# Opening layer norms of linear attention and perceiver folded into the preceding stage's closing norm, and a fourth bank for the context products

## The diff under test

`variances` and `Tail` take a further argument. With `following` set, a tail also forms the reciprocal root for both norms in one, var(1 + eps) + eps^2 to the power -0.5, normalises the sum with it into a tile of its own ahead of X, transposes that tile instead of X, and ACT applies gain and shift in its copy to XT. The mixture's tail does so for linear attention, and linear attention's for the perceiver. Both stages drop their opening norm and project from XT. The copies of the packed weights and biases move to ACT's program in the mixture. In the perceiver the context's products go to bank 3, q and k of two tiles share one bank (banks 0 and 1), v of all four tiles goes to bank 2, and PE's order becomes: projections of lane 0, context transposes, projections of lane 1, context products.

```diff
@@ variances
+            if twice:
+                dve.tensor_scalar(st[i - 2][0:n_rows, 0:tiles, 10], variance, 1.0 + EPS, EPS * EPS, ALU.mult,
+                                  ALU.add).then_inc(S["tail_var2"], 1)
@@ Tail.scalar
+                if self.following is not None:
+                    gain, shift = self.following[1:]
+                    act.activation(io.XT[j], io.ps[j][:, self.bank_x, 0:self.width], ACT.Identity, bias=shift, scale=gain)
+                else:
+                    act.activation(io.XT[j], io.ps[j][:, self.bank_x, 0:self.width], ACT.Copy)
@@ Tail.tensor
-                pe.wait_ge(S["tail_x"], j + 1)
+                pe.wait_ge(S["tail_x" if self.following is None else "tail_xn"], j + 1)
                 for t in range(io.nt):
+                    x = io.X[j][:, t, :] if self.following is None else self.following[0][j][:, t, :]
+                    ins = pe.transpose(io.ps[j][:, self.bank_x, t * P:(t + 1) * P], x, k.w["ident"])
@@ Tail.vector
+        if self.following is not None:
+            for j in io.L:
+                dve.wait_ge(S["tail_rs2"], j + 1)
+                for t in range(io.nt):
+                    ins = dve.tensor_scalar(self.following[0][j][:, t, :], self.Y[j][:, t, :],
+                                            self.st[j][:, t, 6:7], self.st[j][:, t, 11:12], ALU.subtract, ALU.mult)
+                ins.then_inc(S["tail_xn"], 1)
         for j in io.L:
             dve.wait_ge(S["ln_rs"], self.base + j + 1)
...
@@ Tail.gpsimd
+        if self.following is not None:
+            for j in self.io.L:
+                pool.wait_ge(self.S["tail_var2"], j + 1)
+                pool.tensor_tensor(self.st[j][:, :, 11], self.st[j][:, :, 10], self.k.half[:, 0:self.io.nt],
+                                   ALU.pow).then_inc(self.S["tail_rs2"], 1)
         pool_layernorm(self.k, pool, self.S, self.st, self.io.L, tiles=self.io.nt, base=self.base)
@@ l1_mixture
+        tail = Tail(k, S, st, served, following=(xn, w["ln1_w"], w["ln1_b"]), ...)
@@ l1_mixture, scalar
+                for a, packed in enumerate((w["qkv2"], w["bqkv2"])):
+                    act.activation(k.by_place[:, a, 0:D], packed[:, 0:D], ACT.Copy)
+                    for b in (1, 2):
+                        act.activation(k.by_place[:, a, b * D:(b + 1) * D].rearrange("p (d h) -> p d h", d=DH),
+                                       packed[:, b * D:(b + 1) * D].rearrange("p (h d) -> p d h", d=DH), ACT.Copy)
                 act.wait_ge(S["less"], 1)
@@ l2_linear_attention
+        z2 = [z[j][:, :, 0:D] for j in L]
+        tail = Tail(k, S, st, io, base=2, following=(z2, w["ln_l_g"], w["ln_l_b"]), bank=2, ...)
@@ l2_linear_attention, tensor
-                pe.wait_ge(S["by_place"], 2)
-                for j in L:
-                    pe.wait_ge(S["n1"], j + 1)
-                    for t in range(NT):
-                        ins = pe.transpose(ps[j][:, 0, t * P:(t + 1) * P], xn[j][:, t, :], w["ident"])
-                    ins.then_inc(S["n1_ps"], 1)
                 for j in L:
-                    pe.wait_ge(S["n1T"], j + 1)
                     for t in range(NT):
-                        ins = pe.matmul(ps[j][:, t, 0:3 * D], xnT[j][:, t * P:(t + 1) * P], weights[:, :],
+                        ins = pe.matmul(ps[j][:, t, 0:3 * D], XT[j][:, t * P:(t + 1) * P], weights[:, :],
                                         start=True, stop=True)
@@ l2_linear_attention, vector; its ACT copies and POOL powers of this norm go too
-                vector_layernorm(dve, c, S, lambda j, t: X[j][:, t, :], lambda j, t: xn[j][:, t, :], st, "n1", L)
@@ l2_perceiver, tensor
-                for j in L:
-                    pe.wait_ge(S["n"], j + 1)
-                    for t in range(NT):
-                        ins = pe.transpose(ps[j][:, 1, t * P:(t + 1) * P], xn[j][:, t, :], w["ident"])
-                    ins.then_inc(S["n_ps"], 1)
...
+                def project(j):
+                    for t in range(NT):
+                        x = XT[j][:, t * P:(t + 1) * P]
+                        pe.matmul(ps[j][:, t // 2, (t % 2) * 2 * D:(t % 2 + 1) * 2 * D], x, w["xqkv2"][:, 0:2 * D],
+                                  start=True, stop=True)
+                        ins = pe.matmul(ps[j][:, 2, t * D:(t + 1) * D], x, w["xqkv2"][:, 2 * D:3 * D], start=True, stop=True)
+                    ins.then_inc(S["qkv_ps"], 1)
+
+                project(0)
                 for j in L:
                     pe.wait_ge(S["cn"], j + 1)
+                    pe.transpose(ps[j][0:CD, 3, 0:CTX], cn[j][:, :],
+                                 w["ident"][0:CTX, 0:CTX]).then_inc(S["cn_ps"], 1)
+                project(1)
                 for j in L:
                     pe.wait_ge(S["cnT"], j + 1)
+                    pe.matmul(ps[j][0:CTX, 3, 0:2 * D], cnT[j][:, :], w["xkv2"], start=True, stop=True).then_inc(S["ckv_ps"], 1)
-                for j in L:
-                    pe.wait_ge(S["nT"], j + 1)
-                    pe.wait_ge(S["ckv"], j + 1)
-                    for t in range(NT):
-                        ins = pe.matmul(ps[j][:, t, 0:3 * D], xnT[j][:, t * P:(t + 1) * P], w["xqkv2"],
-                                        start=True, stop=True)
-                    ins.then_inc(S["qkv_ps"], 1)
@@ l2_perceiver, scalar
-                    act.activation(sq[j][:, :, :], ps[j][:, :, 0:2 * D], ACT.Square).then_inc(S["sq"], 1)
+                    act.activation(sq[j][:, :, :], both(j), ACT.Square).then_inc(S["sq"], 1)
@@ l2_perceiver, vector
-                variances(dve, c, S, lambda j, t: X[j][:, t, :], st, P, NT, L)
                 variances(dve, c, S, lambda j, t: k.ctx[j][:, :], ctx_st, CTX, 1, L)
-                normalise(dve, S, lambda j, t: X[j][:, t, :], lambda j, t: xn[j][:, t, :], st, "n", L)
                 normalise(dve, S, lambda j, t: k.ctx[j][:, :], lambda j, t: cn[j][:, :], ctx_st, "cn", L, n_rows=CTX,
```

More of the change, by code:

```diff
@@ L240, with variances @@
 LN_SIGNALS = " ln_var ln_rs"
-def variances(dve, c, S, src, st, n_rows, tiles, L, eps=None, first=None):
+def variances(dve, c, S, src, st, n_rows, tiles, L, eps=None, first=None, twice=False):
     def stats(j):
@@ L300, in pool_layernorm @@
                            k.half[0:n_rows, 0:tiles], ALU.pow).then_inc(S["ln_rs"], 1)
+TWICE_SIGNALS = " tail_var2 tail_rs2 tail_xn tail_xn_ps"
 TAIL_SIGNALS = " tail_bias tail_yT_sb tail_y tail_x tail_xT"
@@ L313, in __init__ @@
                  bank_x=2, x_factor=1.0, y_scale=None, y_at=("tail_y", 1, 0), tile_scale=None, ready_from=0,
-                 turned=True, in_sbuf=False, row=None, y_sb=None):
+                 turned=True, in_sbuf=False, row=None, y_sb=None, following=None):
+        self.following = following
         self.k, self.S, self.st, self.io, self.base, self.via = k, S, st, io, base, via
@@ L341, in scalar @@
                 act.wait_ge(S["tail_xT"], j + 1)
-                act.activation(io.XT[j], io.ps[j][:, self.bank_x, 0:self.width], ACT.Copy)
+                if self.following is not None:
[3 more added lines that the diff above has]
+                    act.activation(io.XT[j], io.ps[j][:, self.bank_x, 0:self.width], ACT.Copy)
     def tensor(self, pe):
@@ L355, in tensor @@
             for j in io.L:
-                pe.wait_ge(S["tail_x"], j + 1)
+                pe.wait_ge(S["tail_x" if self.following is None else "tail_xn"], j + 1)
                 for t in range(io.nt):
-                    ins = pe.transpose(io.ps[j][:, self.bank_x, t * P:(t + 1) * P], io.X[j][:, t, :],
-                                       k.w["ident"])
+                    x = io.X[j][:, t, :] if self.following is None else self.following[0][j][:, t, :]
+                    ins = pe.transpose(io.ps[j][:, self.bank_x, t * P:(t + 1) * P], x, k.w["ident"])
                 ins.then_inc(S["tail_xT"], 1)
@@ L389, in add @@
             return c.mark(ins)
-        variances(dve, c, S, lambda j, t: self.Y[j][:, t, :], self.st, P, io.nt, io.L, first=add)
+        variances(dve, c, S, lambda j, t: self.Y[j][:, t, :], self.st, P, io.nt, io.L, first=add,
+                  twice=self.following is not None)
+        if self.following is not None:
[5 more added lines that the diff above has]
+                ins.then_inc(S["tail_xn"], 1)
         for j in io.L:
@@ L2264, in l1_mixture @@
     S = k.signals("logits less exp masks cum disp taken xin h_ps h eo_ps eo gates gd gd2 ct_ps ct y_tile step"
-                  + LN_SIGNALS + TAIL_SIGNALS)
+                  + LN_SIGNALS + TAIL_SIGNALS + TWICE_SIGNALS)
     bank = lambda n: k.psum[:, n, :]
     with k.scratch():
-        st = [k.tmp(f"stats{j}", [P, NT, 10]) for j in L]
+        st = [k.tmp(f"stats{j}", [P, NT, 12]) for j in L]
         p = k.tmp("p", [P, NBR, E]); wk = k.tmp("wk", [P, NBR, E])
@@ L2285, in l1_mixture @@
         ct = room[0:CAP, NL * E * D:NL * E * D + 2 * E * P].rearrange("p (a n) -> p a n", a=2)
```

(75 more changed lines are left out.)

## The program it belongs to

```python
def _layernorm(x, axis=-1, eps=1e-05):
    m = jnp.mean(x, axis=axis, keepdims=True)
    v = jnp.var(x, axis=axis, keepdims=True)
    return (x - m) / jnp.sqrt(v + eps)
...
x = _layernorm(x + _L1_ffn_ref(x, ...), axis=-1)       # mixture of experts
x = _layernorm(x + _L2_attn_ref(x, ...), axis=-1)      # linear attention; opens with layer_norm(x) * ln1_w + ln1_b
x = _layernorm(x + _L2_xattn_ref(ctx_768, x, ...), axis=-1)
# perceiver; opens with layernorm(latents) * ln_l_g + ln_l_b and a layernorm of the context,
# then q, k, v of the latents, k, v of the context, and an RMS norm of q and k
```

## Baseline

| what | value |
|---|---|
| time, median of 3 runs | 910.19 us (908.61 to 912.43) |
| profiled execution, its own time | 911.1 us |
| span of the profiled execution, slowest core | 909.3 us (cores 902.3 to 909.3) |
| mean granted TensorE clock, by core | 0.827 to 0.835 |
| PE busy | 676.5 us (74%) |
| DVE busy | 531.5 us (58%) |
| ACT busy | 319.7 us (35%) |
| POOL busy | 289.4 us (32%) |

### Profiler output for the unedited kernel

The page is one execution under the profiler, slowest core; times in us unless marked ns, Lnnn a source line. Parts: engine busy times, 40 slices in busy tenths (PEclk is TensorE's granted clock), DMA queues, the critical chain, the costliest instruction groups (busy, mean ns, idle before and its releaser), DMA issues. The chain is left out here.

```text
span 909.3 us, 11134 instructions; the slowest of 8 cores (902.3 to 909.3 us)
## 1 busy us (share of the span) xinstructions
PE 676.5 (74%) x3732; PEld 482.6 (53%) x3732; DVE 531.5 (58%) x1541; ACT 319.7 (35%) x734; POOL 289.4 (32%) x329
## 2 busy tenths in 40 slices
PE   3689997697758769998399655275797598489772
PEld 2565543585647745554379534253586466247541
DVE  1866442455598968885451379737544556482444
ACT  2444443342331238775012330032542122225332
POOL 2950100211275226553090149415000335300120
PEclk9878999699878879999589865585899599599675
DMA  8203000000000024000000050003200020100000
GB/s 233 71 0 81 13 1 0 2 1 0 1 0 1 2 90 153 1 1 1 0 1 1 1 185 0 0 1 108 30 1 1 16 64 30 30 1 2 1 0 7
DMA packets 14141, 25.74 MB, mean 28 GB/s; under 512 B 2964, under 2 KB 11060, under 8 KB 13060
## 3 DMA queue, kind: packets, MB, share of 16 engines
q1 hardware_dynamic: 13348, 23.50, 8.9%
q0 software_dynamic: 736, 1.53, 0.5%
HBM read 20.23 MB, written 2.68 MB: 25 GB/s over the span
## 5 line engine op out<-in xcount | busy, mean ns | idle before, releaser
L299 POOL TENSOR_TENSOR stats<-stats,minus_half 128x4 f32<-128x4 f32 (+2 forms) x45 | 43.3, 979 | 298.0 <-DVE stats L273 193.1
L2238 POOL TENSOR_TENSOR prob<-prob,inv 128x385 f32<-128x385 f32 (+1 forms) x48 | 41.8, 872 | 45.2 <-DVE inv L2218 45.1
L1201 DVE TENSOR_REDUCE nmax<-psum 128x4 f32<-128x308 f32 x64 | 28.8, 474 | 27.4 <-PE psum L1027 25.3
L2111 PE MATMUL psum<-QK,XT 128*128 128x385 f32 (+1 forms) x96 | 42.4, 532 | 1.8 <-POOL prob L2232 1.4
L1653 PE MATMUL psum<-h_parts,signs 128*128 128x512 f32 x160 | 40.0, 404 | 0.7 <-ACT XT L439 0.7
L2135 PE MATMUL psum<-pT,in_L2w 128*128 128x512 f32 (+1 forms) x80 | 40.4, 593 | 0.0
L1161 ACT ACTIVATE in_L2w<-psum 128x512 f32<-128x512 f32 (+1 forms) x48 | 28.0, 595 | 32.4 <-PE psum L1059 32.1
L2210 DVE TENSOR_REDUCE nmax<-psum 128x5 f32<-128x385 f32 (+1 forms) x48 | 27.8, 579 | 16.8 <-PE psum L2111 16.8
L1695 DVE SCALAR_TENSOR_TENSOR h_parts<-psum,h_parts 128x512 fp32r<-128x512 f32 x32 | 21.1, 686 | 24.5 <-ACT h_parts L1676 24.5
L1653 PEld LDWEIGHTS psum<-h_parts,signs 128*128 128x128 f32 x160 | 30.5, 193 | 8.0 <-ACT XT L439 1.0
L2121 PEld LDWEIGHTS psum<-in_const,prob 128*128 128x128 f32 x160 | 19.8, 141 | 23.9 <-issue 16.0
(11 more groups left out here) (634 smaller groups left out, 1941.8 us busy)
## 6 DMA issues: line engine op xcount, KB each, us to landing
in_L2w<-in_L2w_dram SPq DMA_DIRECT2D x2, 2048.0 KB, 12.4
query_parts<-q_half SPq DMA_DIRECT2D x32, 64.0 KB, 2.0
in_L1wi<-in_L1wi_dram SPq DMA_DIRECT2D x1, 2048.0 KB, 9.5
in_L1wo<-in_L1wo_dram SPq DMA_DIRECT2D x1, 2048.0 KB, 16.3
in_L1wi<-b_rows SPq DMA_DIRECT2D x1, 2048.0 KB, 9.2
in_L<-in_L_dram SPq DMA_DIRECT2D x1, 1988.0 KB, 11.2
in_L<-in_L_dram SPq DMA_DIRECT2D x1, 1280.0 KB, 18.9
in_L<-in_L_dram SPq DMA_DIRECT2D x1, 1028.0 KB, 13.9
```

What stands on the lines that cost most here:

```text
L299: pool.tensor_tensor(st[j][0:n_rows, 0:tiles, 9], st[j][0:n_rows, 0:tiles, 8], k.half[0:n_rows, 0:tiles], ALU.pow).then_inc(S["ln_rs"], 1)
L1201: dve.tensor_reduce(nmax[j % 2][:, t, HG * g:HG * g + HG], bank(n % 2)[:, 0:SC].rearrange("p (h n) -> p h n", n=CTX), AX.X, ALU.max, negat ...
L2111: pe.matmul(scored(u), XT[j][:, t * P:(t + 1) * P], QK[:, FIRST[hg]:FIRST[hg + 1], j, :], start=True, stop=True).then_inc(S["scores"], 1)
L2238: pool.tensor_tensor(prob[u % R], prob[u % R], rep(inv[u % R], 2, CTX), ALU.mult).then_inc(S["norm"], 1)
```

## Measured

Run time went down by 0.96%.

The changed kernel took 901.81 us in the median (901.10 to 902.59, 8 runs) against 910.52 us (8 runs of the kernel before on the same chip): the ratio is 0.9904, 95% interval 0.9893 to 0.9915, so 8.7 us less. In a later measurement it was 901.42 against 910.37 us, ratio 0.9896 (0.9864 to 0.9928).

What follows compares the result with a forecast made beforehand. The prediction took the latency of a serial chain of short steps on DVE, POOL, PE and ACT as the bound, no engine being full: 910.2 - 7.8 (linear attention) - 6.2 (perceiver) = 896.2 us, range 892 to 901.

Steps and rivals of the forecast that it cites:

- Linear attention's opening: Start of linear attention: 8.4 us of norm, transposes and copy removed, less 0.6 us for a later start, net 7.8 us.
- the second pass: DVE's added normalising pass in the closing tail, 2.14 us long: with scalar operation and handover, next stage starts 0.6 us later.
- Perceiver's opening: Perceiver's start to the end of its squares' sums: 21.8 us becomes 15.0, 6.8 us less, 6.2 net of the tail.
- Everything behind runs unchanged: All work behind the two openings was to keep its time, so no gain or loss was added there.
- a lower clock as the way to a worse time: PE's dense loops, some 2% lower clock, 14 us lost, near 909 us; chances: within 0.5% 0.04, slower 0.02.

Runs made afterwards that it cites:

- linear attention's half alone: Against the kernel before, only linear attention's opening norm joined with the mixture's tail, perceiver left as it was: 906.38 us, ratio 0.9913.
- the perceiver's half alone: Against the kernel before, only the perceiver's opening joined with linear attention's tail, with its new banks and PE order: 907.70 us, ratio 0.9914.
- the first four experiments: Changed kernel with 1.5 us delay, or with pauses filled; kernel before with only linear attention's or perceiver's join: ratios 0.9846, 0.9839, 0.9913, 0.9914.

## Review

### Why the change gained 8.7 us and not the 14 us of the prediction

The prediction, 896 us with a range of 892 to 901, expected 14.0 us; 8.7 us came (ratio 0.9904, 0.9893 to 0.9915), and the time lies 0.8 us above the range.

**The main cause.** Of 13.05 us that the two openings gave up to the perceiver's last score maximum (mean of eight cores), 4.4 us were lost by the start of the next stage, because PE's granted clock fell to 1.2 GHz 11 us earlier in the work (4.8 to 4.9 us behind the last maximum instead of 15.7) than in the kernel before. From the last maximum to the next stage's first product the kernel before takes 19.6 us and the changed one 24.0, on every core and with the same instructions. With one unread product put into each of PE's two pauses of 0.67 us in that drain the stretch is 19.6 us again on all 16 cores of two traces, and the kernel took 896.9 against 901.4 us of the changed kernel on the same chip. That shows that the clock costs the 4.4 us and that the pauses are needed for its fall.

**Linear attention's opening: 7.8 us forecast, 7.3 found.** The mechanism was right. From the tail's first normalising pass to the stage's first work there are 4.8 us (516.88 to 521.65) where there were 4.4 (516.08 to 520.46), so the second pass cost 0.4 us where 0.6 was charged. But PE's 16 projection records took 7.12 us instead of 6.39: they ran at 1.2 GHz for the first 3.5 us instead of 2.1.

**Perceiver's opening: 6.2 us forecast, 6.1 found** (12.79 less 6.74, at the last maximum). The chain from the stage's start to the end of the squares' sums took 15.9 us, not 15.0. To the start of the context's products it took 9.3 us where 7.7 had been added up, for two reasons: lane 0's projections ran wholly at 1.2 GHz (5.5 us, against 2.8 us for lane 1's at 2.4 GHz, together 8.3 instead of 7.1), and the context's normalising, which the sum left out as hidden, took 5.08 us instead of 1.56 while POOL worked in SBUF, so that PE paused 0.8 us for it. From there to the end of the keys it was 4.2 us instead of 4.7. Behind the sums, the first maximum came after 8.1 us instead of 8.8: 0.4 us because ACT had loaded its table and begun the roots before the last sum ended, 0.3 us with the first score products at the higher clock.

**"Everything behind runs unchanged" is the step that failed.** The instructions did run unchanged; their clock did not. The prediction named a lower clock as the way to a worse time, but as one of some 2% in dense loops that had lost their pauses. What came was the reverse: the clock fell where PE still paused, and with the pauses filled it stayed up. The dense loop kept its length (from the first to the last score maximum 41.2 us before, 41.6 after). What changed was one fall in the loop's drain, worth 4.4 us, most of the 5.3 us by which the gain fell short; the openings themselves gave 13.05 us of the 14.0. About 1 us came back in the next two stages.

**Why the fall moved.** A kernel with the perceiver untouched against the changed one, and linear attention begun 1.5 us later, has five cores without the early fall and three with it in one execution. With linear attention's half alone one core of eight has it, with the perceiver's half alone four of eight. So it is not a property of the new banks, the new order or of a denser opening; the same program does either. What differs is where the work lies against the clock's changes. Shortly before the perceiver's first score maximum the clock rises to 2.4 GHz: 1.05 us before it in the kernel before (647.03 to 648.08, core 5), 1.35 us in the changed one (634.37 to 635.72, core 3). The rows are first the kernel before, then the changed one: the stretch, its length, busy time of PE, PEld, DVE, ACT and POOL, granted clock, DMA share and GB/s.

```profile
646.00:647.00 1.00, 1.00 (x4) 0.58 (x3) 0.57 (x1) 0.70 (x2) 0.00 (x0) 0.50 0.00 0
647.10:648.10 1.00, 1.00 (x6) 0.60 (x5) 0.33 (x3) 0.98 (x4) 0.00 (x0) 1.00 0.00 0
```

```profile
633.30:634.30 1.00, 1.00 (x7) 0.88 (x5) 0.23 (x2) 0.79 (x3) 0.00 (x0) 0.50 0.03 8
634.40:635.40 1.00, 1.00 (x4) 0.52 (x4) 0.97 (x2) 1.00 (x2) 0.00 (x0) 1.00 0.00 0
```

And these are the first score maxima of the two, by start and length:

```profile
648.08 0.77 DVE L3056 TENSOR_REDUCE nmax<-psum 128x1 f32<-128x589 f32 x1 [0.67 <-PE psum L2890]
```

```profile
635.72 0.77 DVE L3063 TENSOR_REDUCE nmax<-psum 128x1 f32<-128x589 f32 x1 [0.35 <-PE psum L2903]
```

This distance sorts all 48 cores of the six traces in which the two pauses were left as they are. It is 1.19 to 1.80 us on the 24 cores with the early fall (16 of the changed kernel in two executions, 8 of the delayed kernel and the two halves). On the 24 without it, it is 1.99 to 2.39 us (5 cores) or 0.31 to 1.19 us (19 cores; the kernel before has 1.03 to 1.05, and one core of the delayed kernel lies at 1.19, just at the edge). Of the 16 cores with filled pauses 13 lie within the same 1.19 to 1.80 us, and none has the early fall. So in these traces the early fall went with two things together, the pauses and this position. Why these distances and no others stays open, and that the changed kernel would come to lie there (an early fall on all 16 cores profiled) could not have been read off the trace of before.

The Trainium skill, "TensorE: Matmul & The Clock Gate", section "What's actually happening", says that a block sets the clock by how busy PE has been recently. By that rule a drain with pauses is where a fall is to be looked for, and the trace agrees: the fall at 682.2 us follows two pauses of 0.67 us. The kernel before, with the same two pauses and no fall before the output was projected, shows that the pauses alone do not settle it.

### What to carry to other kernels

A gain in a stage's opening moves all later work against the moments at which PE's clock changes, so each place behind it where PE has short pauses just before dense work (a pipeline's drain ahead of an output projection) can gain or lose some microseconds, here 4.4. Read the granted clock there in the trace of before: if the pauses are there and the clock happens to hold, put the loss of that stretch at the lower clock into the range. Where it falls, a product that nobody reads, placed in the pause and shorter than it, can keep the clock up without delaying anything; here it was worth 4.5 us, in the medians and in the traces.

### What the runs showed of the hardware

- Two pauses of 0.67 us in PE were enough to go with a fall of its clock to 1.2 GHz that lasted 10.2 us, though PE was busy in all of that time (5.00 us of the 5.00 from 682.2 on, 5.20 of the next 5.20). Cores of one execution differ in it, and without the pauses none of 16 cores had it.
- DVE's normalising of the context, two instructions, took 5.08 us beside POOL's memsets and sums in SBUF: they began at 613.11 while POOL was in its power, and ended at 618.19, 0.1 us after the last of POOL's sums. In the kernel before they began just ahead of POOL's sums and took 1.56 us. The Trainium skill, "SBUF — State Buffer", section "Who interferes with whom", says that DVE's `tensor_scalar` can take the port pair that it shares with GpSimd, and that the one that comes second then blocks; the rows agree with that order, and show DVE held over several POOL instructions in a row, but no run here separated the two engines.
- On the chip of the first four experiments cores 0 to 3 showed a third level of the granted clock, 0.81, for some 5 us near 350 us and for 7.3 to 8.7 us at the end of linear attention. It came in all four kernels and only on that die. From the first to the last product of linear attention these cores took 0.5 to 3.9 us longer than the other four of the same trace; how much of that is this level's was not separated. A shift of their later work by it may be why the early fall went partly by die there: with the perceiver's half alone on cores 4 to 7, with the delay on cores 4, 6 and 7, but with linear attention's half alone on core 2.
